# Attention that begins its steps two plain tiles sooner, with the preparation spread anew over VectorE, ScalarE and GpSimd

**Trace summary.** How to read it: one execution, slowest core, us unless ns; L and a number is a source line. 1 busy time by engine, 2 the same in 40 slices (tenths; PEclk the granted TensorE clock), 3 DMA queues, 4 the chain that set the end, 5 groups by cost and what they waited for, 6 DMA issues and landing times. The chain is left out here.

```text
span 1752.1 us, 28217 instructions
## 1 busy us (share of the span) xinstructions
PE 1667.3 (95%) x9208; PEld 887.1 (51%) x9208; DVE 1097.0 (63%) x2380; ACT 857.1 (49%) x1650; POOL 745.3 (43%) x669
## 2 busy tenths in 40 slices
PE   9899999999998998799999977899999999998998
PEld 6333333333337886688888853333333333336664
DVE  5987888788875777122222248587888787873221
ACT  1377766776662433122222210477666666663443
POOL 5847565756000776211111137767666733000000
PEclk9899999999999999899999989799999999998999
DMA  7454555455208100599999858888887855204000
GB/s 199 78 95 102 113 113 97 92 112 101 54 22 297 34 25 19 187 341 354 347 351 351 311 167 163 145 142 159 160 161 142 156 107 102 57 20 157 0 0 12
DMA packets 121216, 247.30 MB, mean 141 GB/s; under 512 B 24466, under 2 KB 25874, under 8 KB 120724
## 3 DMA queue, kind: packets, MB, share of 16 engines
q1 hardware_dynamic: 90804, 186.21, 40.5%
q0 software_dynamic: 20480, 42.04, 11.6%
q10 hardware_dynamic: 9824, 17.70, 2.8%
HBM read 153.05 MB, written 40.47 MB: 110 GB/s over the span
## 5 line engine op out<-in xcount | busy, mean ns | idle before, releaser
L835 DVE TENSOR_REDUCE a1mx<-a1sc 128x1 f32<-128x512 f32 x512 | 331.6, 683 | 93.8 <-PE a1sc L587 92.7
L835 DVE TENSOR_REDUCE a0mx<-a0sc 128x1 f32<-128x512 f32 x512 | 328.0, 683 | 80.5 <-PE a0sc L587 80.3
L774 ACT ACTIVATE a0probs<-a0st 128x512 f32<-128x512 f32 x512 | 277.6, 594 | 149.6 <-PE a0st L608 147.3
L774 ACT ACTIVATE a1probs<-a1st 128x512 f32<-128x512 f32 x512 | 277.6, 594 | 149.3 <-PE a1st L608 146.4
L1311 PEld LDWEIGHTS m0wide<-m0gxT,m0w 128*128 128x128 f32 x1536 | 183.6, 194 | 31.8 <-issue 31.8
L1311 PE MATMUL m0wide<-m0gxT,m0w 128*128 128x128 f32 x1536 | 184.1, 277 | 1.7 <-ACT m0gxT L1365 1.7
L1536 POOL DMA_INDIRECT m0gx<-token_rows,m0tokens x64 | 60.9, 952 | 237.2 <-PE m0tp L1290 226.2
L622 PE MATMUL a0o_ps<-a0probs,a0vz 128*32 128x512 f32 x1024 | 138.1, 612 | 0.2 <-ACT a0probs L774 0.2
L608 PE MATMUL a1st<-a1qst,a1kst 49*128 49x512 f32 x512 | 130.8, 504 | 7.6 <-DMA a1qst<-a1mrow 7.6
L622 PE MATMUL a1o_ps<-a1probs,a1vz 128*32 128x512 f32 x1024 | 137.5, 609 | 0.2 <-ACT a1probs L774 0.2
L608 PEld LDWEIGHTS a1st<-a1qst,a1kst 49*128 49x128 f32 x512 | 48.8, 185 | 175.3 <-ACT a1probs L774 129.5
(11 more groups left out here) (274 smaller groups left out, 2703.3 us busy)
## 6 DMA issues: line engine op xcount, KB each, us to landing
m0w<-in_gate_up SPq DMA_DIRECT2D x64, 768.0 KB, 6.2
m0w<-in_down SPq DMA_DIRECT2D x64, 256.0 KB, 6.8
expert_rows<-m0eo ACTq DMA_DIRECT2D x64, 256.0 KB, 7.2
a0kst<-a0halves SPq DMA_DIRECT2D x96, 128.0 KB, 4.2
a1kst<-a1halves SPq DMA_DIRECT2D x96, 128.0 KB
a0qst<-a0halves SPq DMA_DIRECT2D x93, 128.0 KB, 4.5
a1qst<-a1halves SPq DMA_DIRECT2D x93, 128.0 KB, 5.8
m0w<-in_down SPq DMA_DIRECT2D x64, 128.0 KB, 8.3
```

The source lines that it names most:

```text
L774: nc.scalar.activation(probs[g % PROBS][:, 2 * pair + e, :], st[:, n % BANKS, :], ACT.Exp, scale=scale).then_inc(exp_set, 1)
L835: dve.tensor_reduce(mx[q % 2][:, col:col + 1], sc[:, sc_use[gs, j] % BANKS, :], AX.X, ALU.max, negate=True).then_inc(max_set, 1)
```

**Starting point.**

| | before |
|---|---|
| median of 3 runs (lowest to highest) | 1753.68 us (1749.62 to 1753.74) |
| the profiled execution's own time | 1754.07 us |
| its span | 1752.1 us |
| TensorE busy (share of the span) | 1667.3 us (95%) |
| VectorE busy | 1097.0 us (63%) |
| ScalarE busy | 857.1 us (49%) |
| GpSimd busy | 745.3 us (43%) |
| granted clock of TensorE, mean | 0.973 |

**Computes.**

```python
x = x + L0_xattn(layernorm(x), ctx, ctx, encoding, ...)   # a0: 16 heads, rotary, B=8, C=256, N=512
x = x + L0_ffn(layernorm(x), ...)                         # m0: 64 experts, the best 6 of each token
x = x + L1_xattn(layernorm(x), ctx, ...)                  # a1: 16 heads, no rotary
x = x + L1_ffn(layernorm(x), ...)                         # m1

# an attention, for each batch b and head h of width 16
q, k, v = Wq @ x + bq, Wk @ c + bk, Wv @ c + bv           # a0 turns q and k by the rotary encoding
p   = softmax(q[h].T @ k[h] * scale)                      # 512 x 512
out = Wo @ concat_h(v[h] @ p.T) + bo
```

**Change tried.** The steps begin after 6 plain tiles instead of 8; steps 0 and 2 make two plain tiles each, and the second row maximum is turned in step 1 instead of step 0. The projection q0 of batch 1 leaves the preparation for step 1, k1 and q1 of batch 1 go to steps 2 and 3, and the units k0 and q0 of batch 2 go to quads 2 and 3. VectorE splits k1 of the first batch in both attentions, and q1 too in a1. In a1, ScalarE instead of VectorE writes the ones of `kst`, GpSimd adds the rows of the last tile of batch 1 to X, and three of six rows of tile 1 of batch 0 have a semaphore of their own. Counts of `keep_warm` and of the first warm-up matmuls, the order of the first projections and of some DMAs change with it. The diff, cut to its core:

```diff
+EARLY = 2
...
+    def in_sem(self, b, t, k):
+        return self.late_in if (b, t) == (0, 1) and k >= TOP // 2 else self.rows_in[b][t]
...
-    def first_on_vector(self, dve, b, t, buffers):
-        dve.wait_ge(self.rows_in[b][t], 16 * TOP)
+    def first_on_vector(self, dve, b, t, buffers, choices=range(TOP)):
         i = CT * b + t
-        for k in range(TOP):
+        for k in choices:
+            in_sem = self.in_sem(b, t, k)
+            dve.wait_ge(in_sem, 16 * (TOP // 2 if (b, t) == (0, 1) else TOP))
             dve.tensor_tensor(self.X[:, i, :], self.X[:, i, :], buffers[TOP * t + k], ALU.add)\
                .then_inc(self.rows_added, 1)
             dve.wait_ge(self.rows_added, TOP * i + k + 1)
+    def added_on_pool(self, pool, b, t, buffers, chain):
+        i = CT * b + t
+        pool.wait_ge(self.rows_in[b][t], 16 * TOP)
+        for k in range(TOP):
+            pool.tensor_tensor(self.X[:, i, :], self.X[:, i, :], buffers[TOP * t + k], ALU.add).then_inc(chain, 1)
+            pool.wait_ge(chain, k + 1)
...
+        FIRST_CUT = {2: ("k1", 1), 6: ("q1", 1), 10: ("k0", 2), 14: ("q0", 2)}
+        FIRST_STEPS = (None, ("q0", 1), ("k1", 1), ("q1", 1))
         def unit_of(b, quad, second):
+            if b == 0 and quad >= 2 and (quad, second) != (2, 0):
+                return ("q0", 2) if (quad, second) == (3, 0) else None
             name, ahead = UNITS[quad][second]
             return (name, b + ahead) if 0 <= b + ahead < B else None
-        FIRST = [("k0", 0), ("bo", 0), ("v0", 0), ("v1", 0)]
-        FIRST.insert(4 if collected else 1, ("q0", 0))
-        FIRST += [("k1", 0), ("q1", 0), ("k0", 1), ("q0", 1)]
+        FIRST = [("k0", 0), ("bo", 0), ("v0", 0), ("v1", 0), ("q0", 0), ("k1", 0), ("q1", 0)] if collected else \
+                [("k0", 0), ("q0", 0), ("bo", 0), ("k1", 0), ("q1", 0), ("v0", 0), ("v1", 0)]
+        FIRST += [("k0", 1)]
         O_QUAD = 3
+        def halves_in(g):
+            if g < MT:
+                return [(FIRST_STEPS[g], c) for c in range(CT)]
+            b, quad, at = g // STEPS, g // MT % QUADS, g % MT
+            return [(unit_of(b, quad, at // 2), at % 2)]
+        def finished_in(g):
+            unit, c = halves_in(g)[-1]
+            return unit if c == 1 else None
...
+        def plain_of(g):
+            made = {0: (LEAD - 2, LEAD - 1), 1: (LEAD,), 2: (LEAD + 1, LEAD + 2)}.get(g, (g + LEAD,))
+            return [gs for gs in made if gs < B * STEPS]
+        def turned_in(g):
+            q = 1 if g == 1 else g // MT + 1
+            return q if (g == 1 or g % MT == 0 and g > 0) and q < QUADS * B else None
...
+        def ones_beside_values(engine, p):
+            engine.memset(vz[p][:, :, :, HD:2 * HD], 1.0).then_inc(ones_set, 1)
+        def ones_on_pool(pool, p):
+            pool.memset(kst[p][:].bitcast(F32), 1.0).then_inc(ones_set, 1)
+        def ones_on_scalar(p):
+            nc.scalar.activation(kst[p][:].rearrange("p i (a c) -> p (i a) c", c=128),
+                                 ident[:].unsqueeze(1).broadcast_to([128, PAIRS * N // 128, 128]),
+                                 ACT.Identity, bias=1.0, scale=0.0).then_inc(ones_set, 1)
...
             if not collected:
+                sp.wait_ge(stacks_in["q"], STACK_DMAS)
+                own(sp)
                 rows.on_sync(sp, range(2, B))
             for name in ("k1", "q1"):
                 load_stacks(name, 0)
             store_row_max(0)
-            load_stacks("k0", 1)
             def body(b):
                 for s in range(STEPS):
                     quad, at = s // MT, s % MT
-                    if s in LOADED and b + LOADED[s][1] < B:
+                    if s in LOADED and b + LOADED[s][1] < B and (b or s):
                         load_stacks(LOADED[s][0], b + LOADED[s][1])
                     if s == 0 and b + 2 < B:
...
                         store_values(QUADS * b - 1)
                     if at == 1 and QUADS * b + quad + 1 < QUADS * B:
                         store_row_max(QUADS * b + quad + 1)
+                    if b == 0 and s in (1, 2):
+                        load_stacks(("k0", "q0")[s - 1], 1)
...
-            late = len(FIRST) - 1 if collected else len(FIRST)
             if not collected:
-                for _ in range(40):
+                for _ in range(22):
                     pe.matmul(misc[:, 0:128], ident[:], ident[:], start=True, stop=True)
-            for n in range(late):
+            for n in range(len(FIRST)):
                 if FIRST[n] == ("q0", 0):
-                    keep_warm(sc[:, 0, :], 14 if collected else 2, N)
+                    keep_warm(sc[:, 0, :], 12 if collected else 4, N)
                 for c in range(CT):
                     first_half(n, c)
-            keep_warm(sc[:, 0, :], 4, N)
+            keep_warm(sc[:, 0, :], 5 if collected else 6, N)
             pe.wait_ge(*evacuated(*FIRST[5]))
-            for gs in range(LEAD):
+            for gs in range(LEAD - EARLY):
                 keep_warm(banks[1], 1, C)
                 plain_scores(gs, 0)
                 if gs == MT:
                     turn_max(0)
-                if gs >= LEAD - CT and late < len(FIRST):
-                    first_half(late, gs - (LEAD - CT))
-                else:
-                    keep_warm(banks[1], 1, C)
+                keep_warm(banks[1], 1, C)
                 plain_scores(gs, 1)
...
             def step(g):
                 b, quad, at, q = g // STEPS, g // MT % QUADS, g % MT, g // MT
-                gs = g + LEAD
-                one, two = unit_of(b, quad, 0), unit_of(b, quad, 1)
+                plain = plain_of(g)
                 shifted_scores(g, 0)
-                if gs < B * STEPS:
-                    plain_scores(gs, 0)
-                if at == 0:
-                    if g > 0:
-                        weigh(g - 1)
-                elif at == 1:
-                    unit_half(one, 1)
+                if plain:
+                    plain_scores(plain[0], 0)
+                if len(plain) == 2:
+                    plain_scores(plain[0], 1)
+                if at == 0 and g > 0:
+                    weigh(g - 1)
                 else:
-                    unit_half(two, at - 2)
-                if at == 0 and q + 1 < QUADS * B:
-                    turn_max(q + 1)
+                    for half in halves_in(g):
+                        unit_half(*half)
+                if turned_in(g) is not None:
+                    turn_max(turned_in(g))
                 shifted_scores(g, 1)
-                if gs < B * STEPS:
-                    plain_scores(gs, 1)
-                if at == 0:
-                    unit_half(one, 0)
-                else:
+                if len(plain) == 2:
+                    plain_scores(plain[1], 0)
+                if plain:
+                    plain_scores(plain[-1], 1)
+                if at > 0:
                     weigh(g - 1)
+                elif g > 0:
+                    unit_half(*halves_in(g)[0])
             for g in range(B * STEPS):
                 step(g)
...
             pe.wait_ge(*evacuated(*last_unit))
             for c in range(CT):
                 if c == 1:
-                    keep_warm(st[:, 1, :], 12, N)
+                    keep_warm(st[:, 1, :], 9, N)
...
+            if collected:
+                ones_on_scalar(0)
             act.wait_ge(keys_in, key_dmas)
...
             banks = [misc, st[:, 0, :], st[:, 1, :], st[:, 2, :]]
             for n, (name, b) in enumerate(FIRST):
-                if (name, b) == FIRST[-1]:
-                    max_rows(0)
-                if (name, b) == ("k1", 0):
+                if (name, b) == ("bo", 0) and collected:
+                    ones_on_scalar(1)
+                if (name, b) == ("q1", 0):
                     act.wait_ge(parts_set, number("q0", 0) + 1)
                     stack(act, "q0", 0, range(1, 2))
...
                 elif name[0] == "v":
                     act.wait_ge(ones_set, 4)
                     values_out(name, b, banks[n % len(banks)])
+            max_rows(0)
             def exponentials(g, pair):
                 for e in range(2):
                     n = QUAD * g + 2 * pair + e
...
                 exponentials(g, 1)
                 if at == 0 and q > 0:
                     sums_out(q - 1)
-                if at == 0 and q + 1 < QUADS * B:
-                    max_rows(q + 1)
-                if at == 1:
-                    unit_out(unit_of(b, quad, 0))
-                if at == 3:
-                    unit_out(unit_of(b, quad, 1))
+                if turned_in(g) is not None:
+                    max_rows(turned_in(g))
+                unit_out(finished_in(g))
...
-            def cut_first(name):
+            def turn_first(name):
                 m = number(name, 0)
                 shuffle_unit(name, 0)
                 dve.wait_ge(qf_set, m + 1)
...
+            def cut_turned(name):
+                m = number(name, 0)
+                q = qf[m % 2][:]
```

(138 more changed lines are left out.)

**Forecast.** It took TensorE to be busy almost without a gap in the steady steps, so only the attentions' starts and ends count: 12 us in a1, 10 in a0 and 4 at the ends, 26 us off, giving 1728 us, range 1714 to 1743.

**Outcome.** The kernel now needs 1.3% more time.

The kernel became slower: 1774.42 us, the median of 4 runs (1772.99 to 1780.43), against 1753.71 us before; the ratio over the single runs (not quite the quotient of the two medians) is 1.013, with a 95% interval of 1.0102 to 1.0158.

What follows compares the result with a forecast made beforehand.

Steps and rivals of the forecast that it cites:

- The step that failed: Steady steps: TensorE is busy almost without a gap and the change leaves their work alone; no time was counted for them.
- The start of a1: Start of attention a1: the row-maximum wait of 7.56 us goes, step 0 comes some 16 us sooner, net gain 12 us.
- 7.5 us given back: Steps 0 to 2 of a1: they give back 5.5 us for the two plain tiles and about 2 us for the moved projection.
- 5 us for the clock: First steps of a1: the half clock that followed the idle stretch was counted as a gain of 5 us.
- the two tiles: Ahead of step 0: two plain tiles fewer are eight maxima of 683 ns, 5.5 us sooner, given back in steps 0 to 2.
- The start of a0: Start of attention a0: scores about 4 us sooner, row-maximum waits gone, half clock 4 us cheaper, projection 2 us; net 10 us.
- The ends: End of each attention: 24 keep_warm matmuls become 18, 2.6 us less each; 4 us counted for both ends.
- The way to slower that it named: Steps 0 to 2: VectorE's maxima starve TensorE, half clock, ScalarE waits for GpSimd; 10 us lost per attention, about 1760 us; slower 0.04.

**Why the prediction was wrong.**

It forecast 1728 us, 26 us faster; measured were 1774.42 us, 20.7 us slower than the kernel before. Of these 46 us, 29 lie in steps 12 to 16 of the two attentions, on which the prediction had no term, and some 14 in the two starts, which had brought 8 us by step 4 where 22 us were counted.

**The main cause** is that GpSimd normalises the input of batch 2 too late for the projection q0 of that batch, which the change put at step 12. The diff moves the normalisation from step 7 to step 11 of GpSimd's program: in a0 behind a split, in a1 behind a split and two rounds of loads. TensorE, whose further steps stand behind that projection in its program, stood still for 3.11 us in a0 and 15.05 us in a1, and ran at half clock behind it (0.51 for 13 us in a1). Steps 12 to 16 took 20.6 and 34.0 us instead of 12.8 each, 29 us more. With the normalisation put back to step 7 alone the changed kernel took 1760.95 us, 13.5 us less, and the waits were gone. With this part alone (the later projection, normalisation and split of q0) put on the kernel before it took 1764.38 us, 11.4 us more, nearly all of it in a0; its wait in a1 was only 2.28 us. The rest of the 15.05 us came from the other parts of the change, half because TensorE of the changed kernel reached the projection 6.3 us sooner in a1, half because GpSimd was 6.5 us later.

**The step that failed** is the first one: that the change leaves the work of the steady steps alone, so that only the starts and the ends count. The moved unit and the moved normalisation were in the diff, but the prediction has no term for them: work that only changes its place was put at nothing. Whether the input is there at the new place was left out; in GpSimd's order the normalisation had got work ahead of it that had stood behind it. In a1 it was done 6.4 us ahead of TensorE's need before the change and 15.05 us behind it after.

**Why only 13.5 us of the 20.7 came back.** With the normalisation put back, steps 16 to 20 took 19.5 us in a0 and 24.4 us in a1, against 14.2 and 16.1 us before the change: 13.6 us more, which is where the remaining 7 us and what the starts had gained went. The later place of the projection makes part of it by itself: the split of that q0 is late, SP's program has its stacks ahead of the store of the sums, VectorE waits for the sums (3.35 us in a0), and TensorE for VectorE. In a1 VectorE also waited for rows that GpSimd had loaded late (3.07 us). Putting the projection back to steps 10 and 11, together with some orders of GpSimd and VectorE, removed those waits and brought others (step 4 of a0 at 88.7 instead of about 83 us; 3.82 us for the normalised input in a1), at the same 1761 us. Six kernels with other orders of GpSimd, VectorE and SP, all with the normalisation earlier, took 1759.7 to 1761.3 us, which their runs, up to 12 us apart, do not tell from each other. That these engines' orders have no slack left there fits all of them but was not shown by itself, and no run found an order that beats the kernel before. How to win the remaining 7 us back without a wait elsewhere stays open.

**The start of a1: right in its main step, over-sized.** It said that the wait of 7.56 us for the row maximum goes and step 0 comes 16 us sooner, with 12 us left by the end. (Its terms, 16 us less 7.5 us given back and 5 us for the clock, make 13.5, not 12.) Step 0 came 14.6 us sooner (65.6 instead of 80.2 us after m0) and step 4 came 8.7 us sooner. Three kernels with the same start of a1 had step 4 only 5 to 6 us sooner, so the gain is 5 to 9 us. The 5 us for the clock did not come. TensorE was granted 0.50 for 26 us from 1085 us on, ahead of step 0 already, where the kernel before had been granted 0.52 for 17 us from step 0 on. So the six plain tiles took 20.3 us from the first to the end of the last, and the eight of the kernel before 19.8 us. By step 4 the two tiles brought nothing that can be told: with the normalisation put back to step 7, making all eight ahead of step 0 or two of them in the steps gave step 4 at 97.7 or 97.4 us. VectorE's eight maxima only changed places, as the prediction itself had counted; what was gained came with the earlier store and the scores, which began 7.4 us sooner after m0 where 3 us were counted. Over the whole run, making all eight tiles ahead of step 0 cost 6.9 us (1767.86 us), all of it in a0, where VectorE then made the moments of batch 2, which the normalisation needs, 10.4 us later (118.2 instead of 107.8 us).

**The start of a0: wrong.** It counted 10 us; step 4 came 0.6 us later. The half clock was expected to cost less and cost more: after a new wait of 1.95 us TensorE was granted 0.51 from 33 to 54 us and 0.50 from 54 to 67 us, and the six plain tiles took 21.4 us where the eight had taken 19.7. Yet a full clock alone would not have helped: with the wait covered and the clock at 1.00 until 50 us, step 0 came at 54.46 instead of 54.19 us, because the row maximum landed 8.7 us after its issue, with the DMA engines' share at 1.0. What held that store up is not shown: with the loads of X begun 7 us sooner it still landed 9.2 us after its issue. The prediction had no term for how long the store takes.

**The ends: right.** 24 `keep_warm` matmuls of 10.46 us in all became 18 of 7.89 us with no wait behind them, 2.6 us at each end; 4 us were counted for both, about 5 came.

**The way to slower that it named** was another one: VectorE starving steps 0 to 2 and a clock at half there, at 10 us per attention. The half clock came in both attentions, but up to step 4 it left a0 only 0.6 us behind, and in a1 the steps up to there gave back some 6 us of the 14.6.

**What to carry to other kernels.**

When a unit of work is moved in an in-order program, follow its inputs back through every engine that makes them, and compare when that engine gets to them in its own order with when the consumer now asks; busy shares (43% of the span for GpSimd here) do not tell that. A start that is moved forward is worth only what the slowest of the chains behind it allows: here step 4 of a1 came 8.7 us sooner, and twelve steps later the kernel was 13 us behind, part of the lead having only made the wait longer. Look as closely at the place that a unit is moved to as at the one that it leaves.

**What the hardware showed that was not expected.**

- The clock stayed low long after the wait that lowered it. From 33 to 54 us TensorE had no idle time in the trace, only scores and short `keep_warm` matmuls, and was granted 0.51; the same stage without the wait of 1.95 us ahead of it was granted 1.00 until 50 us.

```profile
31.00:33.00 2.00, 0.12 (x2) 0.15 (x2) 0.00 (x0) 0.27 (x1) 0.68 (x2) 1.00 0.13 18
33.00:54.00 21.00, 21.00 (x48) 8.67 (x48) 14.75 (x24) 0.25 (x1) 11.29 (x11) 0.51 0.98 246
54.00:67.00 13.00, 12.31 (x26) 5.59 (x24) 10.34 (x17) 3.25 (x6) 1.21 (x1) 0.50 0.02 6
```

- VectorE and GpSimd slowed each other. In the changed kernel with the normalisation put back to step 7, VectorE's last adds of rows ran beside GpSimd's (timelines of VectorE and GpSimd in a1); in the changed kernel itself GpSimd's ran when VectorE's were over (third block):

```profile
1063.89 1.42 DVE L150 TENSOR_TENSOR X<-X,a1qst 128x512 f32<-128x512 f32 x2
...
1073.10 5.11 DVE L150 TENSOR_TENSOR X<-X,a1qst 128x512 f32<-128x512 f32 x3
```

```profile
1072.70 3.28 POOL L159 TENSOR_TENSOR X<-X,a1att 128x512 f32<-128x512 f32 x2
1076.06 3.28 POOL L159 TENSOR_TENSOR X<-X,a1rfull 128x512 f32<-128x512 f32 x2
```

```profile
1079.00 2.62 POOL L159 TENSOR_TENSOR X<-X,a1rfull 128x512 f32<-128x512 f32 x2
```

  Alone an add took VectorE 0.71 us; beside GpSimd's it took 1.70 us, and GpSimd's own took 1.64 us, against 1.31 us without VectorE's adds. The three adds of VectorE took 5.11 us here and 2.14 us in the changed kernel, which is part of why the start of a1 differs between them. The Trainium skill, "SBUF — State Buffer", section "Who interferes with whom", says that a VectorE instruction with two SBUF inputs contends with a GpSimd instruction that reads SBUF; this trace agrees in kind, and here both sides were slowed.
